# A transformer block on one core: score masks as two 64-wide products, sums of squares grouped by head, casts moved to ScalarE

### What is the reference?

```python
def rmsnorm(x, w):
    x = jnp.clip(x, -10000.0, 10000.0)
    rms = jnp.sqrt(jnp.maximum(jnp.mean(x * x, axis=-1, keepdims=True), EPS) + EPS)
    return x / rms * w
...
q = rmsnorm(proj(wq_w, wq_b), qn_w)
k = rmsnorm(proj(wk_w, wk_b), kn_w)
v = proj(wv_w, wv_b)
allowed = (i[None, :] <= i[:, None]) & (i[:, None] - i[None, :] < WINDOW)
scores = jnp.einsum('bhqd,bhkd->bhqk', q, k) * scale
scores = jnp.where(allowed[None, None], scores, -jnp.inf)
attn = jax.nn.softmax(scores, axis=-1)
out = jnp.einsum('bhqk,bhkd->bhqd', attn, v)
...
xr = mu_r * x + (1.0 - mu_r) * x_prev
xk = mu_k * x + (1.0 - mu_k) * x_prev
r = jax.nn.sigmoid(jnp.einsum('btc,dc->btd', xr, W_r))
k = jnp.einsum('btc,dc->btd', xk, W_k)
out = r * jnp.einsum('btc,dc->btd', jnp.square(jax.nn.relu(k)), W_v)
...
x = x + attention(layernorm(x))
x = x + ffn(layernorm(x))
```

### Which lines change?

The mask of a bank in the first stage is made by two products of 64 identity columns each, in place of one of 128. The squares are written grouped by head, so that the sum reads contiguous elements. The high parts of x (from PSUM) and of xk are made by ScalarE in place of VectorE. The attention's output lies in another order in its bank, and is normalised by one product per tile in place of two. The inverse roots take two steps of other forms in place of three Newton steps.

```diff
--- before.py
+++ after.py
@@ -209,8 +209,7 @@
         kv_bank = (bank_p[1], bank_p[0], bank_o[1], bank_p[1])
 
 
-        NEWTON = 3
-        RMS_STEPS = 3 + 3 * NEWTON - 1
+        RMS_STEPS = 3 + 4 + 3 - 1
 
         SEED = 0x5F3759DF - (1 << 22)
 
@@ -455,7 +454,9 @@
                 act.wait_ge(qk_clipped, f.after(TILES, t + 1))
                 if past(count := f.after(TILES, t - 1)):
                     act.wait_ge(sumsq_ready, count)
-                nc.scalar.activation(sq[t % 2][:, :], qk[:, t, :], ACT.Square).then_inc(sq_ready, 1)
+                nc.scalar.activation(sq[t % 2][:, :].rearrange("p (g h r) -> p g h r", r=HD, h=GROUP),
+                                     qk[:, t, :].rearrange("p (g r h) -> p g h r", r=HD, h=GROUP),
+                                     ACT.Square).then_inc(sq_ready, 1)
 
             def v_and_squares(f, t):
                 copy_v(f, t)
@@ -482,6 +483,14 @@
                     act.wait_ge(mixed, count)
                 nc.scalar.activation(x2_mu[c % 2], x2T[:, k, 1:L + 1], ACT.Copy,
                                      scale=mu_col[:, which, k:k + 1]).then_inc(halves_ready, 1)
+
+            def high_xk(g, k):
+
+                act.wait_ge(mixed, g.after(2 * KT, k + 1))
+                if k == 0:
+                    if past(count := g.after(KT, 0)):
+                        act.wait_ge(k_done, count)
+                nc.scalar.activation(xk_hi[:, k, :], xk[:, k, :], ACT.Copy).then_inc(xk_hi_ready, 1)
 
             def tanh_r(g, t):
 
@@ -526,7 +535,9 @@
                     v_and_squares(f, 1)
                 if ffn:
                     halves(s, g, 2, attend)
+                    high_xk(g, 0)
                     halves(s, g, 3, attend)
+                    high_xk(g, 1)
                 if front:
                     v_and_squares(f, 2)
                 if attend:
@@ -580,6 +591,10 @@
                             if past(count := e.after(TILES, 0)):
                                 act.wait_ge(v_done, count)
                         nc.scalar.activation(xT[:, k, :], bank_t[k][:, :], ACT.Copy).then_inc(xT_ready, 1)
+                        if k == 0:
+                            if past(count := e.after(TILES, 0)):
+                                act.wait_ge(qk_done, count)
+                        nc.scalar.activation(xT_hi[:, k, :], bank_t[k][:, :], ACT.Copy).then_inc(xT_hi_ready, 1)
 
             act.wait_ge(dve_consts, 1)
             schedule(act, body)
@@ -655,8 +670,8 @@
                 if t == 0:
                     if past(count := f.after(1, 0)):
                         dve.wait_ge(rms_ready, count)
-                nc.vector.tensor_reduce(rms_v[:, 2 * HEADS * t:2 * HEADS * (t + 1)].rearrange("p (g h) -> p g h", h=GROUP),
-                                        sq[t % 2][:, :].rearrange("p (g r h) -> p g h r", r=HD, h=GROUP),
+                nc.vector.tensor_reduce(rms_v[:, 2 * HEADS * t:2 * HEADS * (t + 1)],
+                                        sq[t % 2][:, :].rearrange("p (h r) -> p h r", r=HD),
                                         AX.X, ALU.add).then_inc(sumsq_ready, 1)
 
             def maximum(s, n):
@@ -679,7 +694,7 @@
 
 
                 dve.wait_ge(pv_done, s.after(BANKS, 4 * t + 4))
-                if past(count := s.after(2 * TILES, 2 * t)):
+                if past(count := s.after(TILES, t)):
                     dve.wait_ge(o_normed, count)
                 nc.vector.transpose(o_tok[:, :, :].rearrange("p c r -> p (c r)"), bank_o[t % 2][:, :])\
                     .then_inc(o_turned, 1)
@@ -688,13 +703,11 @@
                 dve.wait_ge(o_inverse, s.after(TILES, t + 1))
                 if past(count := s.after(TILES, t)):
                     dve.wait_ge(oT_ready, count)
-                tok = o_tok[:, :, :].rearrange("p (k o b) r -> p k o b r", k=KT, o=2)
-                inv = o_inv[:, :].rearrange("p (k o b x) -> p k o b x", k=KT, o=2, x=1)
-                for odd in range(2):
-                    nc.vector.tensor_tensor(
-                        o_nrm[:, :, :, HD * odd:HD * odd + HD], tok[:, :, odd, :, 0:HD],
-                        inv[:, :, odd, :, :].broadcast_to([P, KT, 4, HD]), ALU.mult).then_inc(o_normed, 1)
-                dve.wait_ge(o_normed, s.after(2 * TILES, 2 * t + 2))
+                nc.vector.tensor_tensor(
+                    o_nrm[:, :, :, :].rearrange("p k b (o r) -> p (k b o) r", o=2), o_tok[:, :, 0:HD],
+                    o_inv[:, :].rearrange("p (c x) -> p c x", x=1).broadcast_to([P, 16, HD]), ALU.mult)\
+                    .then_inc(o_normed, 1)
+                dve.wait_ge(o_normed, s.after(TILES, t + 1))
                 if t == 0:
                     if past(count := s.after(TILES, 0)):
                         dve.wait_ge(wo_done, count)
@@ -738,22 +751,6 @@
                 nc.vector.scalar_tensor_tensor(gate[:, t, :], gate[:, t, :], 1.0, kv_bank[t][:, 0:D],
                                                ALU.add, ALU.mult).then_inc(kvr_ready, 1)
 
-            def high_xT(e, k):
-
-                dve.wait_ge(xT_ready, e.after(KT, k + 1))
-                if k == 0:
-                    if past(count := e.after(TILES, 0)):
-                        dve.wait_ge(qk_done, count)
-                nc.vector.tensor_copy(xT_hi[:, k, :], xT[:, k, :]).then_inc(xT_hi_ready, 1)
-
-            def high_xk(g, k):
-
-                dve.wait_ge(mixed, g.after(2 * KT, k + 1))
-                if k == 0:
-                    if past(count := g.after(KT, 0)):
-                        dve.wait_ge(k_done, count)
-                nc.vector.tensor_copy(xk_hi[:, k, :], xk[:, k, :]).then_inc(xk_hi_ready, 1)
-
             def stats_1(e, t):
 
                 if t == 0:
@@ -777,16 +774,25 @@
                     dve.wait_ge(qkn_ready, count)
                 nc.vector.tensor_scalar(rms_r[:, :].bitcast(INT32), rms_v[:, :].bitcast(INT32),
                                         -0.5, float(SEED), ALU.mult, ALU.add).then_inc(rms_step, 1)
-                for i in range(NEWTON):
-
-                    dve.wait_ge(rms_step, f.after(RMS_STEPS, 3 + 3 * i))
-                    nc.vector.tensor_tensor(rms_w[:, :], rms_r[:, :], rms_r[:, :], ALU.mult).then_inc(rms_step, 1)
-                    dve.wait_ge(rms_step, f.after(RMS_STEPS, 4 + 3 * i))
-                    nc.vector.scalar_tensor_tensor(rms_w[:, :], rms_w[:, :], -1.0, rms_v[:, :], ALU.mult, ALU.mult)\
-                        .then_inc(rms_step, 1)
-                    dve.wait_ge(rms_step, f.after(RMS_STEPS, 5 + 3 * i))
-                    nc.vector.scalar_tensor_tensor(rms_r[:, :], rms_w[:, :], 1.5, rms_r[:, :], ALU.add, ALU.mult)\
-                        .then_inc(rms_ready if i == NEWTON - 1 else rms_step, 1)
+                dve.wait_ge(rms_step, f.after(RMS_STEPS, 3))
+                nc.vector.tensor_tensor(rms_w[:, :], rms_r[:, :], rms_r[:, :], ALU.mult).then_inc(rms_step, 1)
+                dve.wait_ge(rms_step, f.after(RMS_STEPS, 4))
+                nc.vector.tensor_tensor(rms_w[:, :], rms_w[:, :], rms_v[:, :], ALU.mult).then_inc(rms_step, 1)
+                dve.wait_ge(rms_step, f.after(RMS_STEPS, 5))
+                nc.vector.scalar_tensor_tensor(rms_w[:, :], rms_w[:, :], -5.0 / 3.0, rms_w[:, :], ALU.add, ALU.mult)\
+                    .then_inc(rms_step, 1)
+                dve.wait_ge(rms_step, f.after(RMS_STEPS, 6))
+                nc.vector.scalar_tensor_tensor(rms_r[:, :], rms_w[:, :], 1.25, rms_r[:, :], ALU.add, ALU.mult)\
+                    .then_inc(rms_step, 1)
+
+                dve.wait_ge(rms_step, f.after(RMS_STEPS, 7))
+                nc.vector.tensor_tensor(rms_w[:, :], rms_r[:, :], rms_r[:, :], ALU.mult).then_inc(rms_step, 1)
+                dve.wait_ge(rms_step, f.after(RMS_STEPS, 8))
+                nc.vector.scalar_tensor_tensor(rms_w[:, :], rms_w[:, :], -3.375, rms_v[:, :], ALU.mult, ALU.mult)\
+                    .then_inc(rms_step, 1)
+                dve.wait_ge(rms_step, f.after(RMS_STEPS, 9))
+                nc.vector.scalar_tensor_tensor(rms_r[:, :], rms_w[:, :], 2.25, rms_r[:, :], ALU.add, ALU.mult)\
+                    .then_inc(rms_ready, 1)
 
             def body(s, lead, front, attend, ffn):
                 e, f, g = s.shifted(2), s.shifted(1), s.shifted(-1)
@@ -807,8 +813,6 @@
                         clip(f, QK_AT.index(n) + 1)
                     if lead and n in V_AT:
                         stats_1(e, 2 * V_AT.index(n))
-                    if ffn and n in (9, 12):
-                        high_xk(g, (9, 12).index(n))
                 if lead:
                     aggregate(st1, mv1, e, ln1_stats, ln1_mv)
                 if front:
@@ -854,14 +858,10 @@
                             residual(s, t - 1, bank_p[(t - 1) % 2])
                             if t > 1:
                                 residual_stats(s, t - 2)
-                    if lead and n == BANKS - 1:
-                        high_xT(e, 0)
                     if attend and n % 4 == 3:
                         attended(s, t)
```

(16 more changed lines are left out.)

### Where does the old version spend its time?

The page is one execution under the profiler, slowest core; times in us unless marked ns, Lnnn a source line. Parts: engine busy times, 40 slices in busy tenths (PEclk is TensorE's granted clock), DMA queues, the critical chain, the costliest instruction groups (busy, mean ns, idle before and its releaser), DMA issues. The chain is left out here.

```text
span 1892.5 us, 58040 instructions
## 1 busy us (share of the span) xinstructions
PE 1697.1 (90%) x21541; PEld 1209.7 (64%) x21893; DVE 1530.9 (81%) x3289; ACT 1045.0 (55%) x2081; POOL 904.8 (48%) x828
## 2 busy tenths in 40 slices
PE   2679999999999999999999999999999999999985
PEld 1456666666666666666666666666666666666654
DVE  3768888888888888888888888888888898888853
ACT  0346655555655555565555566555556555656633
POOL 4334555445455545455544545554544554454433
PEclk9789999999999999999999999999999999999988
DMA  2332223333223333322333322233322233333220
GB/s 61 90 92 62 77 71 101 102 103 80 76 70 83 102 102 93 89 62 75 94 102 103 81 78 77 75 102 102 103 74 75 70 91 102 103 89 78 64 57 23
DMA packets 265072, 157.69 MB, mean 83 GB/s; under 512 B 16034, under 2 KB 264611, under 8 KB 264868
## 3 DMA queue, kind: packets, MB, share of 16 engines
q1 hardware_dynamic: 264868, 154.47, 30.3%
HBM read 35.40 MB, written 16.78 MB: 28 GB/s over the span
## 5 line engine op out<-in xcount | busy, mean ns | idle before, releaser
L566 ACT ACTIVATE prob<-bank_s 128x512 f32<-128x512 f32 x512 | 305.1, 596 | 129.1 <-PE bank_s L987 125.9
L411 POOL TENSOR_TENSOR parts<-rest,parts 128x512 bf16<-128x512 f32 x128 | 150.4, 1175 | 397.0 <-ACT parts L508 397.0
L987 PE MATMUL bank_s<-q_st,k_st 99*128 99x64 bf16 (+1 forms) x4096 | 207.1, 194 | 52.7 <-issue 30.5
L447 ACT ACTIVATE v_own<-bank_p 128x256 f32<-128x256 f32 x128 | 48.4, 378 | 357.2 <-PE bank_p L907 357.2
L987 PEld LDWEIGHTS bank_s<-q_st,k_st 99*128 99x128 bf16 (+1 forms) x4096 | 188.3, 100 | 78.1 <-issue 25.1
L670 DVE TENSOR_REDUCE smax<-bank_s 128x4 f32<-128x512 f32 x256 | 172.0, 685 | 10.3 <-PE bank_s L965 10.3
L670 DVE TENSOR_REDUCE smax<-bank_o 128x4 f32<-128x512 f32 x256 | 171.3, 686 | 3.2 <-PE bank_o L965 3.2
L401 POOL TENSOR_SCALAR x_in<-x_in,mv,rstd 128x256 f32<-128x256 f32 x128 | 170.0, 1337 | 5.8 <-POOL rstd L393 5.8
L419 POOL TENSOR_TENSOR xT_lo<-xT,xT_hi 128x512 fp32r<-128x512 f32 x64 | 81.6, 1276 | 178.6 <-DVE xT_hi L747 178.6
L658 DVE TENSOR_REDUCE rms_v<-sq 128x32 f32<-128x512 f32 x128 | 145.8, 1139 | 7.8 <-ACT sq L458 4.6
L684 DVE STREAM_TRANSPOSE o_tok<-bank_o 128x512 f32<-128x512 f32 x128 | 90.7, 708 | 67.1 <-PE bank_o L1007 67.1
(11 more groups left out here) (128 smaller groups left out, 4381.5 us busy)
## 6 DMA issues: line engine op xcount, KB each, us to landing
q_st<-parts SPq DMA_DIRECT2D x384, 128.0 KB, 2.5
k_st<-parts SPq DMA_DIRECT2D x384, 128.0 KB, 2.5
x_in<-x SPq DMA_DIRECT2D x32, 512.0 KB, 3.7
x<-x SPq DMA_DIRECT2D x32, 512.0 KB, 3.5
out<-x SPq DMA_DIRECT2D x32, 512.0 KB, 2.9
q_st<-neg_p SPq DMA_DIRECT2D x96, 16.0 KB, 2.1
xT<-wqkT SPq DMA_DIRECT2D x1, 512.0 KB
w_v<-wvT SPq DMA_DIRECT2D x1, 256.0 KB
```

Source lines behind the costliest of these rows:

```text
L411: nc.gpsimd.tensor_tensor(parts[:, 2, :, P * t:P * t + P], rest[t % 2][:, :, :], parts[:, 1, :, P * t:P * t + P], ALU.subtract)\
L566: nc.scalar.activation(prob[n % 3][:, :, :].rearrange("p h q -> p (h q)"), bank_s[n % 2][:, :], ACT.Exp).then_inc(prob_ready, 1)
L987: last = nc.tensor.matmul(dst[P - (hi - lo):P, WINDOW * j:WINDOW * j + WINDOW], k[0:ROWS, h, lo:hi], q[0:ROWS, h, WINDOW * i:hi], start=Fa ...
```

### How fast was the old version?

| | before |
|---|---|
| median of 3 runs | 1895.16 us (1891.69 to 1896.71) |
| profiled execution, its time | 1894.5 us |
| profiled execution, its span | 1892.5 us |
| PE busy | 1697.1 us (90%) |
| PE weight loads busy | 1209.7 us (64%) |
| DVE busy | 1530.9 us (81%) |
| ACT busy | 1045.0 us (55%) |
| POOL busy | 904.8 us (48%) |
| granted TensorE clock, mean | 0.983 |

### What was predicted before the run?

The prediction took TensorE, 90% busy, to set the pace in mid-run, with VectorE nearly keeping pace in the first score stage. 1895 - 70 (mask) - 13 (sequence boundary) = 1812 us, range 1780 to 1850.

### Did it help?

The edit saved 5.2% of the run time.

The changed kernel took 1797.19 us (median, 1795.53 to 1798.65); the kernel before, timed beside it, 1895.93 us (1891.69 to 1899.99). The ratio is 0.9478, 95% interval 0.9458 to 0.9498: 5.2% faster, some 99 us. The span of the profiled execution fell from 1892.5 to 1796.8 us, 95.7 us or 2.99 us for each of 32 sequences.

A forecast was written before the change was run, and what follows sets the result against it.

The forecast's parts named there:

- The width is the price: First score stage: the first half-width product's weight load idles 0.23 us a step, read as going from 128 columns to 64 and back.
- the mask's term: First score stage: step from 0.67 to about 0.45 us; about 20 width changes saved at 0.11 us, 70 us in 32 sequences.
- That VectorE had to become faster too: First score stage: VectorE nearly keeps pace with TensorE, so must shorten too; 2.8 us freed, enough with little to spare.
- the shorter sums of squares: VectorE in the first score stage: two sums of squares should fall from 1.14 to about 0.65 us, part of 2.8 us freed.
- The boundary between two sequences: TensorE's wait of about 1.2 us for the second layernorm, and the first projection, come forward about 0.4 us, 13 us in all.
- Shorter roots only help a chain that is covered: The shorter inverse roots were said to help only a covered chain; no gain was counted for them.
- The way to the other side: Mask halves run one after the other, ScalarE's strided squares and extra casts delay chains behind: about 1908 us; slower given 0.07.

### Why was the prediction right?

The main cause: in the first score stage TensorE paid about 0.22 us a bank to go from a mask product over 128 columns of the array to score products over 64 and back, and VectorE, whose own work in that stage took 16.31 us a pass, had to be relieved before all of this time could be won. With the mask cut in two 64-wide halves a bank takes 0.45 us in place of 0.67 us. The stretch between the second layernorm's turning and the maxima's fell from 17.22 to 15.00 us a pass: 2.22 us in each of 32, 71 of the 96 us by which the span fell. The rest, 0.77 us a pass or 25 us, was won behind this stage.

**The width is the price: shown.** The prediction read the idle weight load ahead of the first half-width product as the cost of changing width. With two mask products over the full width, 256 columns of the bank each, the kernel took 1869.0 us, the same as with one (1869.0 us), and a bank 0.66 us; with two over half the width 1797.2 us. A second product does not help by itself. Inside the changed kernel the half-width mask is worth 72 us. The second stage of the kernel before bears it out: there mask and scores are both 128 columns wide, and the scores follow a mask of 512 columns after 0.22 us, not 0.32:

```profile
835.49 0.39 PE L981 MATMUL bank_s<-mask_b,ident_b 128*128 128x512 bf16 x1
835.71 0.40 PE L987 MATMUL bank_s<-q_st,k_st 99*128 99x64 bf16 x8
```

What a change of width holds up can be seen in the weight loads: before, the first one for the scores starts 0.32 us after the mask, together with the first score; with equal widths it starts 0.03 us after the mask and 0.21 us ahead of the first score. The Trainium skill states a mechanism, on its page "TensorEngine Tiling (Array Packing)", under Key Properties: "Changing tiling mode (not just tile) drains the TensorE". The trace agrees; no run tells a wait for the array to empty from the late weights by themselves. The price is this case's, 0.11 us for each change of width (0.22 us a bank for two).

**The size of the mask's term: right, in part by luck.** The prediction counted 20 changes of width saved at 0.11 us, 2.2 us a pass and 70 us, and the stage gave 2.22 us. But two of the 20 lie ahead of the second layernorm's turning, where TensorE comes earlier and waits that much longer (1.45 us a pass in place of 1.2, in the two passes between 800 and 913 us), so they won nothing. The other 18 gave 2.02 us: with all of the change but the mask the stretch took 17.02 us, and with the mask as well 15.00. The other 0.20 us, 17.22 to 17.02, came from the rest of the change: in the kernel before, TensorE's turning of the maxima started 0.43 us after its last projection product, held by the last maximum, and 0.23 us with all of the change but the mask. That the two halves of a mask run side by side was read from the score products and is shown by the first score, which starts 0.24 us after the pair of masks.

**That VectorE had to become faster too: right, and more than half of the stage's gain hung on it.** With the mask alone the kernel took 1868.4 us (ratio 0.9843): the stretch was 16.31 us, VectorE's own pace, and TensorE stood 1.15 us a pass for the last maximum. With all of the change but the mask it took 1869.0 us (ratio 0.984), the stretch 17.02 us. The two ratios together would give 3.1%, and the change gives 5.2%. Adding only the casts of xk on ScalarE to the mask brought the stretch to 15.00 us and the time to 1825.3 us. With the casts put back on VectorE in the changed kernel it was 15.64 us and 1818.8 us.

**That the shorter sums of squares are part of what the stage needs: not so, beside the casts.** The prediction added them up with the casts (2.8 us freed, "with little to spare"). With the old squares in the changed kernel the stretch stays at 15.00 us and the time is 1801.9 us. VectorE was 98% busy in the stage by its records, but its own pace was 16.31 us and not 17.22, so it lacked only 1.31 us of TensorE's new 15.00. The casts alone are enough; the sums only shorten the stage (16.31 to 15.64 us) where the casts are missing.

**The boundary between two sequences: the term that was mis-sized, in place and in amount.** The prediction expected 0.4 us a pass, 13 us, at the boundary, from the wait for the second layernorm and from the first projection. From the turning of the next x to the end of a pass 0.13 us were won (6.94 to 6.81), and from there to the second layernorm's turning nothing (5.06 and 5.07 us). Taking other work off VectorE did not help there, because the chain begins with one of TensorE's own last output products. In the kernel after, VectorE stands idle for it before it adds it to x:

```profile
813.81 0.42 DVE L723 TENSOR_TENSOR x<-x,bank_o 128x256 f32<-128x256 f32 x1 [0.97 <-PE bank_o L907]
```

**"Shorter roots only help a chain that is covered": wrong by the traces, though not tested alone.** The gain behind the first stage that the prediction left out is 0.65 us a pass. From the second stage's first scores to the first transposes of q and k went 0.19 us; before, those transposes stood 0.2 us for the normalised q and k in some passes. From the start of the roots to the first normalised tile VectorE took 4.34 us before (829.46 to 833.80 us) and 3.64 after (838.36 to 842.00 us). Every run with the new roots has the short stretch (2.01 or 2.02 us), every run with the old ones the long one (2.17 to 2.23 us); the roots were not put back by themselves, so that it is they is argued. In the second stage 0.21 us went, which all runs with the single normalising product have and none without it (16.91 against 17.12 us); the old roots and casts of x go with the two products in those runs, so this too is argued. The wait for the rows of maxima gave 0.26 us and comes and goes between kernels (2.90 to 3.22 us); what decides it stays open.

**The sum.** 70 + 13 = 83 us were predicted, 71 + 25 = 96 us found in the span. The forecast of 1812 us was 15 us too high, some 12 of them because of the terms behind the stage.

**The way to the other side did not come about.** The prediction put about 1908 us on it, without a working: the two mask halves would run one after the other, and slower squares and extra casts on ScalarE would delay the chains behind them. The mask halves do not run one after the other. ScalarE's square did become slower, 624 to 1180 ns, and its busy share rose from 55% to 65%, but no stretch of TensorE's pass grew.

### What carries over to other kernels?

Where small products alternate with a full-width one on TensorE, compare the start-to-start time of a step with that of products of one width (here 0.67 and 0.45 us). An idle weight load with no named releaser (here 0.23 us) that recurs at each change is a sign of time that may be won by giving the helper product the width of its neighbours.

Before building it, look at the next engine in that very stage, not over the span: VectorE was 81% busy over the span and 98% in the stage, and the mask without its relief kept only 0.91 of 2.22 us. Then look at the step between its instructions: where their records only touch (0.67 us here) it may be following the other engine, and what it can do by itself is seen where they overlap (0.60 us).

A saving ahead of a wait for something else is not won: the two changes of width ahead of the second layernorm gave nothing. When one engine is freed, ask of each wait where its chain begins; where it begins with a product of the waiting engine itself, taking other work off the engine between does not shorten the wait.

### What did the runs show of the hardware that was not expected?

Reading f32 elements with a stride of eight (32 bytes) lengthened an instruction on both engines that did it: the sum of squares of 512 elements took 1139 ns on VectorE with the stride and 680 ns without, the square on ScalarE 1181 ns with it and 624 ns without. The Trainium skill's page "SBUF — State Buffer", in the section "Door 1: The DMA port swizzle (why `[64,N]` ≈ `[32,N]`)", says that consecutive accesses to one line of 16 bytes, at least two to a line, have full bandwidth, that an access which crosses to a new line pays for it, and that four f32 elements can be strided for free. The direction agrees with these numbers; no run here tried another stride.

A busy share near 100% can hide waiting. VectorE's records filled 98% of the first stage before, yet with no work taken from it the stage lost 0.91 us: two maxima in a row that had started 0.67 us apart started 0.60 us apart when their banks came sooner, at nearly the same recorded length (0.69 and 0.68 us).
